# A planned order of work across four engines, written anew: a gated delta-rule layer with a mixture of experts

## The chip, the cores and the metric

One core of a Trainium2 chip. The metric is the device time of one execution in microseconds; all durations below are of one profiled execution. PE is TensorE, DVE is VectorE, ACT is ScalarE, POOL is GpSimd and SP issues the DMAs.

## The reference, cut to what matters

Two residual sublayers on x of 4 x 2048 x 512. The first is a recurrence over tokens with 16 heads of 32 x 32 state each; the second sends each token to one of 16 columns (top 1) and adds a normed result.

```python
q = q / norm(q) / sqrt(DH);  k = k / norm(k)
def step(S, inp):                       # over 2048 tokens
    S = S * a_t[..., None, None]
    kv_mem = einsum('bhd,bhde->bhe', k_t, S)
    delta = (v_t - kv_mem) * beta_t
    S = S + k_t[..., :, None] * delta[..., None, :]
    y_t = einsum('bhd,bhde->bhe', q_t, S)
ctx = rmsnorm(ys) * silu(gate);  x = x + layernorm(ctx @ Wo.T + bo)
logits = similarity(x, col_emb) + sigmoid(gelu(x @ gate_w1 + b1) @ gate_w2 + b2)
# top 1 of 16 columns: gelu(x @ W_cols[e] + b) * weight @ proj_w, layernorms, residual
```

## The kernel before, in words

The tokens are cut into 32 blocks of 64 tokens of each of the 4 sequences (256 rows). A block has two chunks c = 0, 1 of 32 tokens, and a chunk two halves j = 0, 1 of 16. The loop `for b in range(NT + 3)` runs on each engine and works on up to three blocks in one step: `ahead` (projections of block b: q, k, gate, beta, v), `chain` (the recurrence of block b - 1), `after` (output projection, norm and residual of block b - 2, whose router starts), and `late` (logits, choice of column and row slots of block b - 3, from step 3 on). After the loop the experts run over the sorted rows.

Every engine has its own written order, the function `step` in its part. Nothing is reordered at run time: an engine does its list from top to bottom and waits at a semaphore (`take`) where a result of another engine is missing. So what stands behind a waiting instruction waits too.

The recurrence in a chunk: `state_to_u(c)` (PE, L474) multiplies the state S with decayed keys and queries; `solve_half(c, 0)` (DVE, L1131 to L1149) solves 16 tokens in 15 steps of four small operations, `first_half_to_u(c)` (PE, L482) corrects the second half, `solve_half(c, 1)` follows, `change_state(c)` (PE, L496) and `add_to_state` (DVE, L1154) give the new S, and `chunk_to_outputs(c)` (PE, L488) the outputs, which ACT copies out of `u` (L757). The solves need factors: `decay_products(c)` (DVE, L1119, L1122) makes Ak, SP writes Ak to DRAM (L325) and fetches it back spread over partitions (`fetch_pairs`, L339, eight DMAs for each half), and POOL multiplies by beta (`pairs_times_beta`, L978, 7 and 8 instructions). POOL also makes kd (L986), kqd (L967), lax (L992), Sd (L962), ctxT (L998) and the residual sum x1 (L1026).

The router's end: `ranks()` (PE, L558 to L564) sums one-hot rows into a bank of `work`; `rows_of_tokens()` (DVE, L1219 to L1224) reads that bank and makes `slot`; POOL adds the bias to `xfw` (L1012), scatters two times 128 rows (L1014), and goes on with Sd and pairs(1, 1), and then x1. `token_stats(x1, ...)` on DVE follows x1, and it stands ahead of `solve_half(1, 1)` in DVE's list. ACT norms x1 into `xfw` (L717), which PE turns (L452).

All other products of PE go through three PSUM banks, `work`. `TURNS` lists their uses within a step; use number n takes bank n % 3 and waits until the last use of that bank has been read. A use must be issued in the order of the list:

```python
BANK = {use: n % NW for n, use in enumerate(TURNS)}
before = holder.get(BANK[use])
if before:
    pe.wait_ge(s[before[0]], before[1])
```

Four projections (`project`, L435) of one name and half make 4 products of 256 columns; ("qk", n), ("gate", hp), ("beta", hp) and ("v", hp) are uses of 8 products each.

## Time and profile before

| | us |
|---|---|
| median of the three runs shown | 3220.03 |
| the runs | 3233.86, 3220.03, 3213.17 |
| profiled execution, its own time | 3233.86 |
| its span, first to last instruction | 3231.8 |

The profiled execution is 13.8 us above the median. Its span is 2.1 us below its own time. The page gives busy time of PE as 2817.5, DVE 2378.8, POOL 1932.2 and ACT 1662.3 us. Blocks fill the time from about 60 to 2800 us; the experts have the rest.

### The profile page before, as it was taken

How to read it: one execution, taken by the hardware profiler on the slowest of the kernel's cores; microseconds unless marked ns; L12 is line 12 of the kernel's file. 1: busy time of each engine (PE TensorE's matmuls, PEld its weight loads, DVE VectorE, ACT ScalarE, POOL GpSimd, SP SyncE). 2: the span in 40 equal slices, each digit the busy share in tenths (PEclk: the TensorE clock that was granted, in tenths of full speed). 3: DMA queues.
4: the chain of work that ended last, by engine and by line, in shares of the span. 5: the costliest groups of instructions: out<-in, count | busy, mean ns of one | idle time of the engine just before them, and what ended most of it. 6: DMA issues, size and time to landing. Idle time of an engine off the chain costs nothing.

```text
span 3231.8 us, 125104 instructions
## 1 busy us (share of the span) xinstructions
PE 2817.5 (87%) x51176; PEld 2187.3 (68%) x51176; DVE 2378.8 (74%) x10710; ACT 1662.3 (51%) x4105; POOL 1932.2 (60%) x2903
## 2 busy tenths in 40 slices
PE   4889999999999999999999999999999997547774
PEld 3767777777777777777777777777777775324442
DVE  1567777777767777777777777777777777458986
ACT  2335555555555555555555455555555554336664
POOL 0546566665656665666666666666566665317887
PEclk9889999999999999999999999999999998668987
DMA  3455545554554554555555555555455554446773
GB/s 111 113 120 133 125 121 124 128 129 120 130 121 123 129 134 119 122 124 134 126 127 133 129 132 130 130 133 129 120 131 127 130 128 121 122 158 121 126 127 61
DMA packets 349964, 403.81 MB, mean 125 GB/s; under 512 B 31168, under 2 KB 293952, under 8 KB 348880
## 3 DMA queue, kind: packets, MB, share of 16 engines
q1 hardware_dynamic: 332752, 362.10, 45.1%
q0 software_dynamic: 16640, 33.71, 5.6%
q8 instruction: 404, 6.62, 0.9%
q14 instruction: 168, 1.38, 0.2%
HBM read 323.97 MB, written 75.93 MB: 124 GB/s over the span
## 4 chain that ended last, share of the span: by engine, by line
PE 67%; ACT 15%; DVE 8%; issue 7%; POOL 1%; ACTq 1%; DMA 0%; DVEq 0%; POOLq 0%
PE work L435 29%; PE work L528 8%; PE u L474 4%; PE work L536 4%; PE work L444 4%; PE kkq L465 3%; PE su L496 3%; PE u L488 2%; PE u L681 2%; DVE u L1147 2%; PE work L452 2%; DVE Ut L1144 2%; ACT kq L925 2%; PE work L546 1%; ACT qsq L768 1%
## 5 line engine op out<-in xcount | busy, mean ns | idle before, releaser
L978 POOL TENSOR_TENSOR pairs<-pairs,beta 128x240 f32<-128x240 f32 (+14 forms) x1920 | 896.1, 501 | 837.6 <-DMA pairs<-pair_rows 837.6
L435 PE MATMUL work<-xT,w_sb 128*128 128x256 f32 x5120 | 1244.2, 395 | 11.2 <-issue 9.3
L435 PEld LDWEIGHTS work<-xT,w_sb 128*128 128x128 f32 x5120 | 985.3, 197 | 207.4 <-issue 65.0
L1147 DVE TENSOR_TENSOR u<-u,Ut 128x120 f32<-128x120 f32 (+14 forms) x3840 | 714.8, 229 | 0.0
L1144 DVE TENSOR_TENSOR Ut<-pairs,u 128x120 f32<-128x120 f32 (+14 forms) x3840 | 698.0, 221 | 3.0 <-POOL pairs L978 1.5
L1131 DVE TENSOR_TENSOR u<-vT,u 128x128 f32<-128x128 f32 x256 | 62.6, 290 | 348.2 <-PE u L474 334.1
L528 PE MATMUL work<-wo_sb,ctxT 128*128 128x512 f32 x512 | 249.9, 633 | 7.8 <-POOL ctxT L998 4.3
L767 ACT ACTIVATE kq<-work 128x512 f32<-128x512 f32 x128 | 76.4, 597 | 328.5 <-PE work L435 325.6
L681 PEld LDWEIGHTS u<-kq,xfT 128*128 128x128 f32 x640 | 88.8, 213 | 138.4 <-ACT kq L925 134.3
L528 PEld LDWEIGHTS work<-wo_sb,ctxT 128*128 128x128 f32 x512 | 97.1, 200 | 110.9 <-issue 103.9
L1160 DVE TENSOR_TENSOR kq<-kq,qr 128x512 f32<-128x512 f32 x128 | 158.4, 1274 | 16.5 <-ACT qr L775 16.5
L681 PE MATMUL u<-kq,xfT 128*128 128x128 f32 x640 | 103.1, 310 | 69.9 <-ACT kq L925 67.1
L444 PE MATMUL work<-qsq,squares 128*128 128x512 f32 x256 | 143.4, 643 | 15.5 <-ACT qsq L768 13.2
L787 ACT ACTIVATE dec<-dec 128x512 f32<-128x512 f32 x64 | 39.9, 623 | 227.3 <-POOL dec L1008 227.3
L967 POOL TENSOR_TENSOR kqd<-kq,eg 128x1024 f32<-128x1024 f32 x64 | 150.7, 2355 | 10.0 <-DVE kq L1160 10.0
L774 ACT ACTIVATE qr<-work 128x512 f32<-128x512 f32 x128 | 76.7, 599 | 150.3 <-PE work L444 143.7
L474 PEld LDWEIGHTS u<-kqd,S 32*32 32x32 f32 x8192 | 119.5, 106 | 49.1 <-issue 49.1
L465 PE MATMUL kkq<-kq 32*32 32x64 f32 x8192 | 145.8, 230 | 5.3 <-issue 4.5
L1006 POOL TENSOR_TENSOR dec<-dec,xn 128x512 f32<-128x512 f32 x64 | 81.3, 1270 | 107.7 <-DVE xn L1262 107.7
L465 PEld LDWEIGHTS kkq<-kq 32*32 32x32 f32 x8192 | 133.6, 115 | 17.4 <-issue 15.5
L474 PE MATMUL u<-kqd,S 32*32 32x64 f32 x8192 | 131.3, 216 | 15.6 <-issue 15.6
L482 PE MATMUL u<-Ak,delT 16*32 16x16 f32 x8192 | 85.9, 181 | 48.7 <-issue 32.3
(237 smaller groups left out, 5269.6 us busy)
## 6 DMA issues: line engine op xcount, KB each, us to landing
pairs<-pair_rows SPq DMA_DIRECT2D x512, 256.0 KB, 3.5
pairs<-pair_rows SPq DMA_DIRECT2D x512, 224.0 KB, 3.6
xt<-in_x SPq DMA_DIRECT2D x66, 256.0 KB, 4.1
pair_rows<-Ak SPq DMA_DIRECT2D x64, 256.0 KB, 2.5
x<-in_x SPq DMA_DIRECT2D x64, 256.0 KB, 4.7
out<-x SPq DMA_DIRECT2D x64, 256.0 KB, 3.3
wo_sb<-xs_rows SPq DMA_DIRECT2D x30, 258.0 KB
w_sb<-in_w_in SPq DMA_DIRECT2D x1, 5120.0 KB, 14.9
```

Source lines behind the costliest of these rows:

```text
L435: mm = pe.matmul(w[:, half * BT:(half + 1) * BT], w_sb[:, f, j * D + hg * P:j * D + (hg + 1) * P], xT[:, f, :], start=(f == 0), stop=(f == ...
L444: pe.matmul(w, blk1, qsq[n % 2][:], start=True, stop=True).then_inc(s["ss_full"], 1)
L465: on_tiles(lambda g, q, q_half: pe.matmul(kkq[q, g], kq[q, g, c, 0, :], kq[q, g, c].rearrange("p a t -> p (a t)"), start=True, stop=True))\
L474: on_tiles(lambda g, q, q_half: pe.matmul(u[q, g].rearrange("p a t -> p (a t)"), S[q, g, :], kqd[c][q, g].rearrange("p a t -> p (a t)"), s ...
L528: mm = pe.matmul(w, flat(ctxT[:, hg * B + tb * BL:hg * B + (tb + 1) * BL, :]), wo_sb[:, hg, :], start=(hg == 0), stop=(hg == KD - 1))
L536: mm = pe.matmul(w[:, n * BT:(n + 1) * BT], gw1_sb[:, f, n * P:(n + 1) * P], xfT[:, f, :], start=(f == 0), stop=(f == KD - 1))
L681: mm = pe.matmul(m_hp[m % 2], wcur[m % 2][:, f, :], xsT[m % 2][:, f, :], start=(f == 0), stop=(f == KD - 1))
L967: link(nc.gpsimd.tensor_tensor(kqd[c][:], kq[:, :, c], eg[:, :, c * C:(c + 1) * C].unsqueeze(2).to_broadcast([P, G, 2, C]), ALU.mult), "kq ...
L978: ins = nc.gpsimd.tensor_tensor(a, a, beta[:, :, t:t + WID[t0]], ALU.mult)
L1144: link(v.tensor_tensor(Ut[:, g, 0:n], pr[:, g], uk[:, g, at:at + 1].to_broadcast([P, G // 2, n]), ALU.mult), behind=1)
L1147: link(v.tensor_tensor(uk[:, g, at + 1:at + 1 + n], uk[:, g, at + 1:at + 1 + n], Ut[:, g, 0:n], ALU.subtract), f"pairs_free{j}" if i and t ...
L1160: link(v.tensor_tensor(unit(kq, hp)[:, :, :, 1 - j, :], unit(kq, hp)[:, :, :, 1 - j, :], per_chunk(qr[n][:]), ALU.mult), "kq_ready")
```

## The change

The lists of all four engines are written in another order, and `TURNS` with them. Every operation with its shape stays, and SP's list is the same. In the diff, `take` is a wait for a semaphore.

```diff
--- before.py
+++ after.py
@@ -52,9 +52,9 @@
 
 
 TURNS = [
-    ("xT", 0), ("rms", 0), ("xT", 1), ("rms", 1), ("logits",), ("qk", 0), ("ss", 0), ("qk", 1), ("qk", 2), ("G", 0),
-    ("G", 1), ("ss", 1), ("wo", 0), ("wo", 1), ("rank",), ("qk", 3), ("ss", 2), ("gate", 0), ("ss", 3), ("gate", 1),
-    ("beta", 0), ("beta", 1), ("xfT", 0), ("v", 0), ("xfT", 1), ("hid",), ("v", 1),
+    ("xT", 0), ("xT", 1), ("rms", 0), ("rms", 1), ("logits",), ("qk", 0), ("qk", 1), ("ss", 0), ("qk", 2), ("ss", 1),
+    ("G", 0), ("G", 1), ("wo", 0), ("wo", 1), ("rank",), ("ss", 2), ("qk", 3), ("gate", 0), ("ss", 3), ("gate", 1),
+    ("beta", 0), ("beta", 1), ("xfT", 0), ("xfT", 1), ("v", 0), ("hid",), ("v", 1),
 ]
 BANK = {use: n % NW for n, use in enumerate(TURNS)}
 BANK["alpha",] = BANK["logits",]
@@ -567,16 +567,14 @@
 
             def step(p, chain, after, ahead, late):
 
+                if chain:
+                    state_to_u(0)
                 if ahead:
                     take(pe, "xn_ready", TB)
                     turn("xT", xn, 0)
+                    turn("xT", xn, 1)
                 if after:
                     outputs_squares_sum(0)
-                if chain:
-                    state_to_u(0)
-                if ahead:
-                    turn("xT", xn, 1)
-                if after:
                     outputs_squares_sum(1)
                 if late:
                     gate_logits(0)
@@ -584,23 +582,23 @@
                 if chain:
                     key_products(1)
                 if ahead:
-                    project("qk", 0, 0, 0)
                     take(pe, "xT_ready", 2)
                     log_alpha(0, late)
                     log_alpha(1, late)
+                    project("qk", 0, 0, 0)
                     project("qk", 0, 0, 1)
                 if chain:
                     first_half_to_u(0)
                 if ahead:
-                    squares_sum(0)
                     project("qk", 0, 1, 0)
                     project("qk", 0, 1, 1)
+                    squares_sum(0)
                     project("qk", 1, 0, 0)
+                    project("qk", 1, 0, 1)
+                    squares_sum(1)
                     take(pe, "lax_ready")
                     decays(0)
-                    project("qk", 1, 0, 1)
                     decays(1)
-                    squares_sum(1)
                 if chain:
                     change_state(0)
                 if after:
@@ -610,16 +608,15 @@
                     chunk_to_outputs(0)
                 if after:
                     output_projection(1)
+                if chain:
+                    state_to_u(1)
                 if late:
                     ranks()
                 if ahead:
+                    squares_sum(2)
                     project("qk", 1, 1, 0)
-                if chain:
-                    state_to_u(1)
-                if ahead:
-                    squares_sum(2)
+                    project("qk", 1, 1, 1)
                     project("gate", 4, 0, 0)
-                    project("qk", 1, 1, 1)
                     project("gate", 4, 0, 1)
                     squares_sum(3)
                     project("gate", 4, 1, 0)
@@ -631,16 +628,15 @@
                     project("beta", 3, 0, 1)
                     take(pe, "kq_ready", 4)
                     key_products(0)
+                if ahead:
                     project("beta", 3, 1, 0)
+                    project("beta", 3, 1, 1)
                 if after:
                     take(pe, "xf_ready", TB)
                     turn("xfT", xfw, 0)
-                if ahead:
-                    project("beta", 3, 1, 1)
+                    turn("xfT", xfw, 1)
+                if ahead:
                     project("v", 2, 0, 0)
-                if after:
-                    turn("xfT", xfw, 1)
-                if ahead:
                     project("v", 2, 0, 1)
                 if chain:
                     change_state(1)
@@ -830,25 +826,25 @@
                     link(nc.scalar.activation(alog[:, 2, :], alog[:, 0, :], ACT.Abs))
                     link(nc.scalar.activation(alog[:, 2, :], alog[:, 2, :], ACT.Exp, scale=-1.0))
                     nc.scalar.activation(alog[:, 3, :], alog[:, 2, :], ACT.Ln, bias=1.0).then_inc(s["la_l_ready"], 1)
+                if late:
+                    take(act, "lg_ready")
+                    nc.scalar.activation(lt[:, 1], lt[:, 1], ACT.Exp, scale=-1.0).then_inc(s["sig_ready"], 1)
+                if ahead:
                     take(act, "kt_ready", 2, free=2)
                     take(act, "kqd_ready", 2, free=2)
                     copy_and_square(0)
                     copy_and_square(1)
                     inverse_norm(0)
                     copy_and_square(2)
+                    inverse_norm(1)
                     take(act, "kd_ready", 2, free=2)
                     copy_decays(0, 1 - p)
-                    inverse_norm(1)
                     copy_decays(1, 1 - p)
                 if late:
-                    take(act, "lg_ready")
-                    nc.scalar.activation(lt[:, 1], lt[:, 1], ACT.Exp, scale=-1.0).then_inc(s["sig_ready"], 1)
                     take(act, "d_ready")
                     nc.scalar.activation(lt[:, 3], lt[:, 2], ACT.Exp).then_inc(s["e_ready"], 1)
                 if after:
                     take(act, "ctx_raw", 2)
-                if ahead:
-                    pair_decays(0)
                 if chain:
                     copy_outputs(0)
                 if ahead:
@@ -859,6 +855,7 @@
                     token_norm(y_rn, y_mv)
                     norm_tokens(y, y, y_rn, "zn_ready")
                 if ahead:
+                    pair_decays(0)
                     pair_decays(1)
                     copy_gate(p, 0)
                     inverse_norm(3)
@@ -875,8 +872,8 @@
                     if chain:
                         take(act, "vb_free")
                         take(act, "pr_ready", 8)
+                    beta_sigmoid(0)
                     gate_tanh(p, 0)
-                    beta_sigmoid(0)
                     gate_tanh(p, 1)
                     beta_sigmoid(1)
                 if after:
@@ -888,13 +885,13 @@
                     take(act, "hid_full")
                     for n in range(HID // P):
                         link(nc.scalar.activation(hT[n], bank("hid")[:, n * BT:(n + 1) * BT], ACT.Gelu, bias=gb1_sb[:, n:n + 1]), "h_ready")
+                load_ln_exp()
+                if chain:
+                    copy_outputs(1)
                 if ahead:
                     take(act, "gate_used", 2)
                 if chain:
-                    copy_outputs(1)
                     square_outputs(0)
-                load_ln_exp()
-                if chain:
                     square_outputs(1)
                 if ahead:
                     copy_values(1)
@@ -981,17 +978,16 @@
             def step(p, chain, after, ahead, late, added):
 
                 if chain:
+                    decay_state(p, 0)
+                    decay_k_and_q(1)
+                    pairs_times_beta(0, 1)
                     for c in range(NC):
                         take(pool, "kt_ready")
                         link(nc.gpsimd.tensor_tensor(kd[c][:], kd[c][:], dec[:, :, c * C + C - 1:c * C + C].to_broadcast([P, G, C]),
                                                      ALU.mult), "kd_ready")
-                    decay_k_and_q(1)
-                    pairs_times_beta(0, 1)
                 if ahead:
                     take(pool, "la_ready")
                     nc.gpsimd.tensor_copy(lax, la[:].unsqueeze(3).to_broadcast([P, TB, H, DH])).then_inc(s["lax_ready"], 1)
-                if chain:
-                    decay_state(p, 0)
                 if after:
                     for hp in range(2):
                         take(pool, "ctx_raw")
@@ -1232,17 +1228,16 @@
                     take(dve, "uk_full")
                     solve_half(0, 0)
                     decay_products(1)
+                if after:
+                    normed_outputs(0)
+                    normed_outputs(1)
                 if ahead:
                     alpha_argument()
                 if late:
                     take(dve, "c_ready")
                     logits_of_columns()
-                if after:
-                    normed_outputs(0)
                 if ahead:
                     log_alpha()
-                if after:
-                    normed_outputs(1)
                 if chain:
                     take(dve, "corr_full")
                     solve_half(0, 1)
@@ -1254,23 +1249,24 @@
                     output_rows(0)
                 if chain:
                     add_to_state()
-                if late:
-                    weigh_columns()
                 if ahead:
                     for hp in range(2):
                         take(dve, "g_copied")
                         link(v.transpose(gT[hp], flat(unit(dec, hp))), "gT_ready")
+                if late:
+                    weigh_columns()
                 if after:
                     token_stats(y, y_mv, 0, "y_mv_ready")
+                if ahead:
+                    next_tokens_stats()
+                if after:
                     output_rows(1)
                     token_stats(y, y_mv, 1, "y_mv_ready")
-                if ahead:
-                    next_tokens_stats()
+                if chain:
+                    take(dve, "uk_full")
+                    solve_half(1, 0)
                 if late:
                     rows_of_tokens()
-                if chain:
-                    take(dve, "uk_full")
-                    solve_half(1, 0)
                 if ahead:
                     scale(1)
                     scale(2)
@@ -1283,15 +1279,14 @@
                     take(dve, "dec_ready", 2)
                 if chain:
                     take(dve, "corr_full")
-                    solve_half(1, 1, {4: lambda: decay_products(0)} if ahead else {})
+                    solve_half(1, 1, {PARTS[1]: lambda: decay_products(0)} if ahead else {})
                 elif ahead:
                     decay_products(0)
                 if ahead:
                     gate_values(p, 0)
+                    gate_values(p, 1)
                 if chain:
                     add_to_state()
-                if ahead:
-                    gate_values(p, 1)
 
             dve.wait_ge(loaded, ALL)
             link(v.memset(eps6[:], 1e-6))
```

PE, in a step with all four parts, from the ranks to the first gate product. Before (work0 to work2 are the three banks, L435 the projections, L474 `state_to_u(1)`):

```order
L558 MATMUL work2<-ohs,squares 128x32 [waits ss_read,oh_ready]
L561 MATMUL work2<-ohs,squares 128x16
L564 MATMUL work2<-ohs,squares 128x16 x2
L435 MATMUL work0<-xT,w_sb 128x256 [waits wo_read]
L435 MATMUL work0<-xT,w_sb 128x256 x3
L474 MATMUL u<-kqd1,S 32x64 [waits S_ready,uq_free,kqd_ready]
L474 MATMUL u<-kqd1,S 32x64 x63
L444 MATMUL work1<-qsq0,squares 128x512 [waits wo_read,q_sq_ready]
L435 MATMUL work2<-xT,w_sb 128x256 [waits rank_read]
L435 MATMUL work2<-xT,w_sb 128x256 x3
L435 MATMUL work0<-xT,w_sb 128x256 x4
L435 MATMUL work2<-xT,w_sb 128x256 x4
```

After:

```order
L474 MATMUL u<-kqd1,S 32x64 [waits S_ready,uq_free,kqd_ready]
L474 MATMUL u<-kqd1,S 32x64 x63
L558 MATMUL work2<-ohs,squares 128x32 [waits eg_ready,oh_ready]
L561 MATMUL work2<-ohs,squares 128x16
L564 MATMUL work2<-ohs,squares 128x16 x2
L444 MATMUL work0<-qsq0,squares 128x512 [waits wo_read,q_sq_ready]
L435 MATMUL work1<-xT,w_sb 128x256 [waits wo_read]
L435 MATMUL work1<-xT,w_sb 128x256 x7
L435 MATMUL work2<-xT,w_sb 128x256 [waits rank_read]
L435 MATMUL work2<-xT,w_sb 128x256 x7
```

`state_to_u(1)` moved ahead of the ranks, the third sum of squares ahead of the fourth qk product, and the wait `rank_read` is still that of the first gate product. In both, bank 2 goes from rank to gate 0.

DVE, around the third solve (`uk_full` stands at its first instruction, slot is made by the last of the five small steps). Before:

```order
L1107 BN_STATS stats<-xt 128x6 [waits dve_step]
L1108 BN_AGGR x_mv<-stats 128x2 [waits dve_step]
L1219 TENSOR_TENSOR lt<-work2,rows 128x32 [waits rank_full]
L1221 TENSOR_TENSOR rows<-rows,work2 128x16 [waits dve_step]
L1222 TENSOR_TENSOR lt<-lt,oh 128x32
L1223 TENSOR_REDUCE slotf<-lt 128x2 [waits dve_step]
L1224 CAST slot<-slotf 128x2 [waits dve_step]
L1131 TENSOR_TENSOR u<-vT,u 128x8x16 [waits uk_full]
...
L1149 STREAM_TRANSPOSE delT1<-u 128x512 [waits pairs_free0]
L1160 TENSOR_TENSOR kq<-kq,qr1 128x16x32 [waits q_r_ready]
L1160 TENSOR_TENSOR kq<-kq,qr2 128x16x32 [waits q_r_ready]
```

After (old L1107 is L1103, L1131 is L1127, L1149 is L1145, L1219 is L1215):

```order
L1103 BN_STATS stats<-y 128x6 [waits wo_read]
L1104 BN_AGGR y_mv<-stats 128x2 [waits dve_step]
L1127 TENSOR_TENSOR u<-vT,u 128x8x16 [waits uk_full]
...
L1145 STREAM_TRANSPOSE delT1<-u 128x512 [waits pairs_free0]
L1215 TENSOR_TENSOR lt<-work2,rows 128x32 [waits rank_full]
L1217 TENSOR_TENSOR rows<-rows,work2 128x16 [waits dve_step]
L1218 TENSOR_TENSOR lt<-lt,oh 128x32
L1219 TENSOR_REDUCE slotf<-lt 128x2 [waits dve_step]
L1220 CAST slot<-slotf 128x2 [waits dve_step]
L1156 TENSOR_TENSOR kq<-kq,qr1 128x16x32 [waits q_r_ready]
L1156 TENSOR_TENSOR kq<-kq,qr2 128x16x32 [waits q_r_ready]
```

The five small steps moved from ahead of the solve to behind it; the solve's 60 and more instructions are cut here.

PE, the end of a step. Before:

```order
L435 MATMUL work0<-xT,w_sb 128x256 [waits ss_read]
L435 MATMUL work0<-xT,w_sb 128x256 x3
L452 MATMUL work1<-squares,xfw 128x128 [waits gate_read,xf_ready]
L452 MATMUL work1<-squares,xfw 128x128 x3
L435 MATMUL work0<-xT,w_sb 128x256 x4
L435 MATMUL work2<-xT,w_sb 128x256 [waits beta_read]
L435 MATMUL work2<-xT,w_sb 128x256 x3
L452 MATMUL work0<-squares,xfw 128x128 [waits beta_read]
L452 MATMUL work0<-squares,xfw 128x128 x3
L435 MATMUL work2<-xT,w_sb 128x256 x4
L496 MATMUL su<-delT1,kd1 32x32 [waits kd_ready,delT_ready]
L496 MATMUL su<-delT1,kd1 32x32 x63
```

After:

```order
L435 MATMUL work0<-xT,w_sb 128x256 [waits ss_read]
L435 MATMUL work0<-xT,w_sb 128x256 x7
L452 MATMUL work1<-squares,xfw 128x128 [waits gate_read,xf_ready]
L452 MATMUL work1<-squares,xfw 128x128 x3
L452 MATMUL work2<-squares,xfw 128x128 [waits beta_read]
L452 MATMUL work2<-squares,xfw 128x128 x3
L435 MATMUL work0<-xT,w_sb 128x256 [waits beta_read]
L435 MATMUL work0<-xT,w_sb 128x256 x7
L496 MATMUL su<-delT1,kd1 32x32 [waits kd_ready,delT_ready]
```

The first value product moved from bank 2, ahead of the second turn of `xfw`, to bank 0 behind it; the bank it now takes is freed by the second read of beta.

## Rows read from the trace of the kernel before

**Rows 1.** The page: the span and the first line of its part 1.

```profile
span 3231.8 us, 125104 instructions
...
PE 2817.5 (87%) x51176; PEld 2187.3 (68%) x51176; DVE 2378.8 (74%) x10710; ACT 1662.3 (51%) x4105; POOL 1932.2 (60%) x2903
```

**Rows 2.** Timeline of PE, ranks of b = 3 and b = 31: start us, us, instruction.

```profile
310.93 0.30 PE L558 MATMUL work<-ohs,squares 128*128 128x32 f32 x2
...
2673.74 0.30 PE L558 MATMUL work<-ohs,squares 128*128 128x32 f32 x2
```

**Rows 3.** Timeline of PE, one block from 1609 to 1695 us.

```profile
1609.84 0.66 PE L452 MATMUL work<-squares,xfw 128*128 128x128 f32 x4 [2.00 <-ACT xfw L717]
1610.33 5.31 PE L435 MATMUL work<-xT,w_sb 128*128 128x256 f32 x16
...
1617.73 1.29 PE L496 MATMUL su<-delT,kd 32*32 32x32 f32 x128
...
1627.46 0.60 PE L452 MATMUL work<-squares,xn 128*128 128x128 f32 x4
...
1628.85 1.99 PE L474 MATMUL u<-kqd,S 32*32 32x64 f32 x128
...
1658.49 3.70 PE L528 MATMUL work<-wo_sb,ctxT 128*128 128x512 f32 x8
...
1685.22 0.24 PE L482 MATMUL u<-Ak,delT 16*32 16x16 f32 x4 [1.94 <-issue]
...
1694.91 3.62 PE L435 MATMUL work<-xT,w_sb 128*128 128x256 f32 x16
```

**Rows 4.** Busy us in a stretch; the granted clock is the number behind POOL.

```profile
1611.00:1614.00 3.00, 3.00 (x9) 2.44 (x8) 3.00 (x26) 2.93 (x6) 0.00 (x0) 0.54 0.49 119
```

**Rows 5.** Timeline of DVE in the same block.

```profile
1630.98 0.49 DVE L1131 TENSOR_TENSOR u<-vT,u 128x128 f32<-128x128 f32 x2 [8.87 <-PE u L474]
...
1645.78 0.49 DVE L1131 TENSOR_TENSOR u<-vT,u 128x128 f32<-128x128 f32 x2 [0.41 <-PE u L482]
...
1662.73 0.68 DVE L1182 TENSOR_TENSOR y<-work,bo_sb 128x512 f32<-128x512 f32 x1
...
1671.16 0.17 DVE L1224 CAST slot<-slotf 128x2 int32<-128x2 f32 x1
1671.65 0.49 DVE L1131 TENSOR_TENSOR u<-vT,u 128x128 f32<-128x128 f32 x2 [0.32 <-PE u L474]
...
1680.91 0.72 DVE L1149 STREAM_TRANSPOSE delT<-u 128x512 f32<-128x512 f32 x1
...
1687.75 0.47 DVE L1131 TENSOR_TENSOR u<-vT,u 128x128 f32<-128x128 f32 x2
```

**Rows 6.** Timeline of POOL behind slot: first and last before the last pairs.

```profile
1671.41 2.36 POOL L1012 TENSOR_TENSOR xfw<-xfw,pb_sb 128x1024 f32<-128x1024 f32 x1 [0.76 <-DVE slot L1224]
...
1681.35 2.48 POOL L1026 TENSOR_TENSOR x<-x,y 128x512 f32<-128x512 f32 x2
```

**Rows 7.** Timeline of ACT at the block's end: x1's norm, table load, second beta.

```profile
1688.45 0.28 ACT L736 ACTIVATE nsc<-x_mv,eps 128x2 f32<-128x2 f32 x1
...
1692.77 1.28 ACT L712 ACT_TABLE_LOAD   x1
...
1697.47 0.72 ACT L812 ACTIVATE beta<-beta,half 128x512 f32<-128x512 f32 x1
```

**Rows 8.** SP's issues, and then the landing of the loads of xt.

```profile
1609.24 0.38 SPq L325 DMA_DIRECT2D pair_rows<-Ak  x1
...
1645.77 11.50 SPq L339 DMA_DIRECT2D pairs<-pair_rows  x8
...
DMA to landing us min/median/max: 3.4/4.1/6.0
```

**Rows 9.** Timeline of DVE in step b = 32.

```profile
2767.78 0.72 DVE L1149 STREAM_TRANSPOSE delT<-u 128x512 f32<-128x512 f32 x1
...
2771.66 0.46 DVE L1131 TENSOR_TENSOR u<-vT,u 128x128 f32<-128x128 f32 x2
```

6 lines of the change are left out of this document (3 added, 3 removed).

## The prediction

> **What bounds the kernel now.** I read the page first: the profiled execution has a span of 3231.8 us, and PE is busy for 87% of it [rows 1]. The views by stretch say the same of the 32 blocks in the middle, so the question is what one block costs. The product of ranks occurs once in every block from the fourth on, in steps b = 3 to 34; between b = 3 and b = 31 it starts at 310.93 and 2673.74 us, so 28 periods take 2362.8 us and one takes 84.4 us [rows 2]. Then I read the timeline of PE over one block, call for call [rows 3]: PE has no long wait; the reader should see that it is fed almost without a break. Its largest regular wait is 2.00 us for `xfw`, and there is one break of about 2 us per block at changing places that nothing in the profile releases (here 1.94 us before L482). The 16 products behind the wait for `xfw` take 5.31 us where the same 16 take 3.62 us a block later [rows 3], and the granted clock of that stretch is 0.54 of full speed, that is mostly 1.2 instead of 2.4 GHz [rows 4]. The Trainium skill (TensorE: Matmul & The Clock Gate, on HAM oscillation) says in its words that waiting makes PE start the next piece cold; the trace agrees here, and the price used below is the 1.7 us between the two rows.
>
> DVE, POOL and ACT all have idle time, but DVE's four solves, POOL's factors and the DMA of the pairs form a chain around the block that is nearly as long. So an order that makes PE wait for this chain at a new place can make the chain the bound. I therefore walk the new order along it. S is the moment at which PE is done with the last value product and a new block begins; in this block of the old trace S is 1627.46, where the first transpose of `xn` starts [rows 3]. Old line numbers are used throughout.
>
> **The change, part by part.** No instruction is added or removed; PE's steady block has the same products. All cost is in waits.
>
> (a) Start of the block. PE now issues `state_to_u(0)` (1.9 us) first; before it stood behind four transposes and a sum of squares and started at 1628.85 [rows 3], 1.4 us after S. So DVE's first solve starts at S+2.1, against 1630.98 = S+3.5 [rows 5]. Its four operands (S, kqd, the free half of u, beta) are all ready then. A solve takes 9.3 us to its last transpose and 0.7 for that (1671.65 to 1680.91, 0.72 [rows 5]), 10.0 with it. The DVE work between the first two solves is the same, 3.9 us, plus about 0.5 for the round trip to ACT for the logarithm, which both normed outputs no longer cover. Solve (0,1) starts at S+16.4, against 1645.78 = S+18.3 [rows 5]; in the old order it waited for PE, now PE has delivered at about S+15. Gain so far 1.9 us.
>
> (b) PE arrives at `change_state(0)` at about S+25 and waits 1.3 us for that solve's transpose (S+26.3). This and the first output projection (1.2 us by the rows of su, and 3.7 us, start 1658.49 in the old trace [rows 3]) bring DVE to `output_rows(0)` at S+31.3. Old start: 1662.73 = S+35.2 [rows 5]. 3.9 us are gained up to here. The DVE work from there to the third solve is 7.3 us (1662.73 to 1671.65, 8.9, less 0.93 for the ranks' five small steps and 0.7 of waits). The third solve starts at S+38.7 against S+44.1, since `state_to_u(1)` now comes ahead of ranks and qk 3. It ends at S+48.7, 5.4 us early.
>
> (c) Here the lead is lost. `rows_of_tokens`, which stood ahead of the third solve (last step 1671.16 [rows 5]), now stands behind it. It does two things. It releases bank 2 of work, which the first gate product takes next: PE reaches that product at S+42.6, and the release comes at S+49.1, a stop of 6.5 us. And its `slot` starts POOL's tail: bias, two scattered rows, Sd, seven factors, two residual sums, which run without a break from 1671.41 to 1683.83, that is 12.4 us [rows 6]. In the old order slot came at 1671.3 = S+43.9. Now it comes at S+49.7, so x1 is ready at S+62.2. Before, the solve hid this tail; now DVE has only 4.5 us of scales beside it. The last statistics end near S+63.1 and the fourth solve starts there, against 1687.75 = S+60.3 [rows 5]. PE's stop does not add to this, since PE is done with the correction by S+60 even at half clock.
>
> (d) End of the block. ACT needs 4.3 us from x1's statistics to xfw (1688.45 to 1692.77), and 4.3 us from there to the second beta read (1692.77 to 1697.47, less a wait of 0.4) [rows 7]. The order of tanh and beta sums to the same. With the banks as renumbered the first value product takes the bank that this read frees, so it starts at S+63.1+8.6 = S+71.7; before it took another bank and went first. Behind it PE has v 0, 16 products of 3.5 us in all (the second row above, 3.62, less the overlap of its end), and then su, hidden, outputs and v 1, which take 9.7 us from 1617.73 to 1627.46 [rows 3]. New S at 84.9 us. PE waits some 2 us ahead of v 0, as in the old trace ahead of xfT, and now the slow products are on the path: 0 to 1.7 us, taken as 1.5, since nearly every such wait in the old trace has them behind it. That gives 86.4. The sudden breaks of PE are 2 us and more, but only about a third of the block is PE's on this path: of the 2.5 us by which the old mean of 84.4 stands above its clean blocks (about 82), I take 0.6. Forecast period 87.0, so 2.6 us more in each of the 29 blocks b = 3 to 31, 75 us.
>
> (e) POOL at the start: kd and lax go behind the factors of (0,1). The factors of (0,1) are bound by their DMA, which ends some 13 us behind that of (0,0) for the same eight fetches as the 11.50 us below [rows 8]. So kd is ready at about S+21 and needed at S+26; lax at S+23 and needed at S+23.5. Nothing, but within 1 us of something. (f) `decay_products(0)` moves from step 4 to step 7 of the fourth solve: 1.8 us later for Ak(0), less a wait for PE of up to 1.25. From its write (1609.24) to the fetch of (1,0) SP needs 36.5 us, the fetch takes 11.50 [rows 8], and xt lands 4.1 us after its issue [rows 8]: about Ak+51 to 52. DVE wants xt at S+35. Ak(0) is ready at S+69.2, 17 us ahead of the next S, so this lands at S+34 to S+35. Nothing, if the period is 86 or more; up to 1 us otherwise. (g) ACT's moved copies, pair decays and squares go into its idle time, 0 each; copying the outputs early lets `state_to_u(1)` go at once, which is in (b).
>
> (h) Tail: in step b = 32 nothing else hides POOL's 12.4 us. There the third solve's transpose started at 2767.78 and the fourth solve at 2771.66 [rows 9]. Now it starts at 2768.5+0.9+12.4+1.0 = 2782.8, 11 us later. Steps 1 and 2 have no ranks and gain by (a) and (b) about 3 us each, -6. The mixture of experts is untouched, 0.
>
> Sum: 75+11-6 = +80 us, on the profiled execution's 3233.9 us 3314 us. The median of the runs shown is 13.8 lower, 3220.0, so 3300 us.
>
> **Rivals.** *Nothing lost*: the ranks' delay eats just the lead. If v 0 runs at full clock and breaks of PE are hidden, the period is 84.9, +0.5, 14 us in 29 blocks, and with the ends (+5) 3239 us. For it: all parts of the chain are measured; against: the stretch at 0.54 [rows 4] behind a wait of 2.00 us. *Faster*: the tail of POOL does not decide, because DVE gets to the ranks in time for PE to stay the bound. This needs POOL's tail to end at S+57 or earlier. Then the wait for xfw goes, worth 2.0 us alone and 3.7 with the slow products behind it; with 2.9 a block that is -84 us, 3136 us. It decides once slot comes before S+44; against it stands the program order, in which a solve of 10 us lies ahead. *The loop of DMA*: Ak(0) is later, and factors, kd, lax and xt follow it around. Each loop is 84 to 85 us by (e) and (f), so breaks in any of them add up instead of hiding. One to two more us a block, price +45, 3345 us. *The change does nothing*, because PE's order is the same in effect: the renumbered banks and moved ranks exclude it, so it has no more than a part of the second case.
>
> **How the numbers follow.** Forecast (chain over slot, 3300) 0.55, with its own range 3265 to 3330; the loop of DMA 0.2; nothing lost 0.15; faster 0.1, of which the full 84 us is the far end. The range reaches into nothing lost and the DMA case: 3225 to 3365. One per cent, 32 us, is about what a measurement can tell from no change. Slower by more: 0.55+0.2 and a little of the third case, 0.77; within it 0.14; faster 0.09.
>
> **What would show it.** In the profile after: a wait of PE of 5 to 7 us ahead of the first gate product for the ranks' read; POOL's xfw sum about 5 us later from the block's start and running into the fourth solve's wait; DVE waiting 5 to 8 us for POOL's x1 in every block, where it waited for none; ranks 86 to 88 us apart. DVE's wait for `state_to_u(0)` should shrink by a few us. The prediction is wrong if PE is still without that wait, or if ranks are 84 us or less apart. If DVE waits for pairs (L1144 behind L978) or for xt, the loop of DMA is right.

## The result, and the profile after

| | before | after |
|---|---|---|
| median of 4 runs each, us | 3222.74 | 3474.93 |
| the runs, us | 3213.17 to 3233.86 | 3465.81 to 3475.79 |
| ratio, 95% interval | | 1.0775 [1.0735, 1.0815] |
| profiled execution, its own time / its span | 3233.86 / 3231.8 | 3470.64 / 3468.3 |
| mean granted clock of PE | 0.939 | 0.909 |

The change costs 7.8%, 252 us. The forecast was 80 us, with the right sign and the right wait, and a third of the size; the time lies outside the range. Rows of the page of the changed kernel that answer to [rows 1], and two of its costliest groups (line, engine, operation, out<-in, count | busy us, mean ns of one | idle before, releaser):

```profile
span 3468.3 us, 125046 instructions
PE 2887.7 (83%) x51176; PEld 2252.4 (65%) x51176; DVE 2583.5 (74%) x10710; ACT 1662.8 (48%) x4105; POOL 1913.3 (55%) x2903
L435 PE MATMUL work<-xT,w_sb 128*128 128x256 f32 x5120 | 1327.8, 418 | 201.5 <-DVE rows L1217 151.6
L1156 DVE TENSOR_TENSOR kq<-kq,qr 128x512 f32<-128x512 f32 x128 | 346.0, 2724 | 137.3 <-ACT qr L771 137.3
```

The third line is the wait that was forecast: PE's projections wait 151.6 us in all for the ranks' read. The fourth is one that was not. The 128 scales of q and k on DVE, the same instructions on the same data, took 158.4 us before, 1274 ns each, and take 346.0 us now, 2724 ns each. That is 5.9 us more in each block, and the reader should notice that it hides in *busy* time: no list of waits shows it.

The time is in the blocks. The ranks of b = 3 and b = 31, on PE (start us, duration us; the answer to [rows 2]):

```profile
301.13 0.41 PE L558 MATMUL work<-ohs,squares 128*128 128x32 f32 x2
...
2897.89 0.41 PE L558 MATMUL work<-ohs,squares 128*128 128x32 f32 x2
```

28 periods take 2596.8 us, 92.74 each, against 84.39: 8.35 us a block more, 234 us in 28 periods. Up to the first ranks the new kernel is 9.8 us faster (301.13 against 310.93), and from the last ranks shown to the end of the span it needs 570.4 against 558.1 us, 12.3 more. The three make the difference of the spans, 236.5 us.

One block on PE, from a start of the block to the next, as in [rows 3] (the brackets give the idle time before and who ended it):

```profile
1562.97 1.99 PE L474 MATMUL u<-kqd,S 32*32 32x64 f32 x128
...
1603.66 3.62 PE L435 MATMUL work<-xT,w_sb 128*128 128x256 f32 x16
1612.01 6.33 PE L435 MATMUL work<-xT,w_sb 128*128 128x256 f32 x16 [4.73 <-DVE rows L1217]
1618.17 1.02 PE L444 MATMUL work<-qsq,squares 128*128 128x512 f32 x2
...
1638.18 5.20 PE L435 MATMUL work<-xT,w_sb 128*128 128x256 f32 x16 [1.62 <-ACT beta L807]
1643.31 1.29 PE L496 MATMUL su<-delT,kd 32*32 32x32 f32 x128
...
1653.04 1.99 PE L474 MATMUL u<-kqd,S 32*32 32x64 f32 x128
```

PE stops 4.73 us for the ranks' read, and the 8 gate products behind it (16 records) take 6.33 us instead of 3.62. Windows of this stretch (us, PE, PEld, DVE, ACT and POOL busy, granted clock, DMA share, GB/s) show the clock at its lower level, as [rows 4] did in the old kernel:

```profile
1609.00:1612.00 3.00, 0.00 (x0) 0.00 (x0) 2.93 (x22) 2.84 (x10) 0.00 (x0) 0.75 0.52 107
1612.00:1615.00 3.00, 2.99 (x7) 2.45 (x8) 2.93 (x5) 1.64 (x3) 2.44 (x1) 0.50 0.00 0
1615.00:1618.00 3.00, 3.00 (x10) 2.38 (x10) 0.83 (x1) 0.00 (x0) 2.42 (x3) 0.61 0.23 88
```

So the stop is paid twice: 4.7 us of waiting, and 2.7 us of slow products. The sum of squares behind those products feeds, through ACT's inverse norm, the fourth scale on DVE. DVE in the same block, against [rows 5]:

```profile
1610.95 0.72 DVE L1145 STREAM_TRANSPOSE delT<-u 128x512 f32<-128x512 f32 x1
...
1612.31 0.17 DVE L1220 CAST slot<-slotf 128x2 int32<-128x2 f32 x1
1612.39 3.44 DVE L1156 TENSOR_TENSOR kq<-kq,qr 128x512 f32<-128x512 f32 x2
1620.58 7.23 DVE L1156 TENSOR_TENSOR kq<-kq,qr 128x512 f32<-128x512 f32 x1 [4.76 <-ACT qr L771]
1627.74 0.68 DVE L1103 BATCH_NORM_STATS2 stats<-x 128x6 f32<-128x512 f32 x1
...
1629.50 0.47 DVE L1127 TENSOR_TENSOR u<-vT,u 128x128 f32<-128x128 f32 x2
```

And POOL, against [rows 6]:

```profile
1612.56 2.72 POOL L1008 TENSOR_TENSOR xfw<-xfw,pb_sb 128x1024 f32<-128x1024 f32 x1 [9.79 <-DVE slot L1220]
...
1618.04 1.07 POOL L959 TENSOR_TENSOR Sd<-S,eg_end 128x512 f32<-128x512 f32 x1
1619.06 4.00 POOL L975 TENSOR_TENSOR pairs<-pairs,beta 128x240 f32<-128x240 f32 x7
1623.03 2.48 POOL L1022 TENSOR_TENSOR x<-x,y 128x512 f32<-128x512 f32 x2
1625.48 2.92 POOL L975 TENSOR_TENSOR pairs<-pairs,beta 128x128 f32<-128x128 f32 x8
```

Read the two together. POOL starts at slot, as forecast, and x1 is ready at 1625.51. DVE could take x1's statistics then. But it stands in the fourth scale, which began at 1620.58 inside POOL's seven factors and is not done until 1627.74, in the middle of the next eight. The fourth solve starts 4.0 us behind x1, where the forecast had 0.9. In the mean of the 20 blocks between 600 and 2500 us it is 3.8, and the fourth scale takes 7.2 us in the mean.

### The profile page after: what moved, and what is told of

Read it like the earlier page. It is cut to its first block, busy times and chain, and to the rows that moved or that the text cites. A ratio compares the mean times of both kernels' runs of the same rounds, so it can differ in the third digit from the quotient of the medians.

```text
span 3468.3 us, 125046 instructions
## 1 busy us (share of the span) xinstructions
PE 2887.7 (83%) x51176; PEld 2252.4 (65%) x51176; DVE 2583.5 (74%) x10710; ACT 1662.8 (48%) x4105; POOL 1913.3 (55%) x2903
## 4 chain that ended last, share of the span: by engine, by line
PE 53%; DVE 26%; ACT 11%; issue 4%; DMA 2%; POOL 1%; ACTq 1%; SPq 0%; DVEq 0%; POOLq 0%
PE work L435 23%; DVE kq L1156 6%; DVE u L1143 5%; DVE Ut L1140 5%; PE work L528 5%; PE work L536 3%; DVE stats L1103 3%; PE u L474 3%; PE work L444 2%; PE su L496 2%; PE u L677 2%; PE kkq L465 2%; PE work L504 2%; PE u L488 2%; DMA pairs<-pair_rows 1%
## 5 line engine op out<-in xcount | busy, mean ns | idle before, releaser
L435 PE MATMUL work<-xT,w_sb 128*128 128x256 f32 x5120 | 1327.8, 418 | 201.5 <-DVE rows L1217 151.6
L975 POOL TENSOR_TENSOR pairs<-pairs,beta 128x240 f32<-128x240 f32 (+14 forms) x1920 | 870.4, 489 | 936.8 <-DMA pairs<-pair_rows 936.7
L435 PEld LDWEIGHTS work<-xT,w_sb 128*128 128x128 f32 x5120 | 1061.6, 211 | 433.9 <-DVE rows L1217 163.2
L1140 DVE TENSOR_TENSOR Ut<-pairs,u 128x120 f32<-128x120 f32 (+14 forms) x3840 | 689.1, 216 | 3.7 <-POOL pairs L975 2.4
L1156 DVE TENSOR_TENSOR kq<-kq,qr 128x512 f32<-128x512 f32 x128 | 346.0, 2724 | 137.3 <-ACT qr L771 137.3
L1127 DVE TENSOR_TENSOR u<-vT,u 128x128 f32<-128x128 f32 x256 | 61.8, 287 | 320.2 <-PE u L474 292.3
L1008 POOL TENSOR_TENSOR xfw<-xfw,pb_sb 128x1024 f32<-128x1024 f32 x32 | 85.9, 2684 | 359.1 <-DVE slot L1220 359.1
L474 PEld LDWEIGHTS u<-kqd,S 32*32 32x32 f32 x8192 | 121.2, 106 | 55.6 <-issue 55.5
L474 PE MATMUL u<-kqd,S 32*32 32x64 f32 x8192 | 135.0, 216 | 17.9 <-issue 17.7
L465 PE MATMUL kkq<-kq 32*32 32x64 f32 x8192 | 132.4, 219 | 20.8 <-DVE kq L1156 19.9
L465 PEld LDWEIGHTS kkq<-kq 32*32 32x32 f32 x8192 | 121.4, 107 | 35.2 <-DVE kq L1156 30.8
L797 ACT ACTIVATE silu<-work 128x512 f32<-128x512 f32 x64 | 38.1, 596 | 208.4 <-PE work L435 208.4
L1150 DVE TENSOR_TENSOR S<-Sd,su 128x512 f32<-128x512 f32 x64 | 44.0, 688 | 113.8 <-PE su L496 112.8
```

Of the source, the lines that this page charges most:

```text
L435: mm = pe.matmul(w[:, half * BT:(half + 1) * BT], w_sb[:, f, j * D + hg * P:j * D + (hg + 1) * P], xT[:, f, :], start=(f == 0), stop=(f == ...
L465: on_tiles(lambda g, q, q_half: pe.matmul(kkq[q, g], kq[q, g, c, 0, :], kq[q, g, c].rearrange("p a t -> p (a t)"), start=True, stop=True))\
L474: on_tiles(lambda g, q, q_half: pe.matmul(u[q, g].rearrange("p a t -> p (a t)"), S[q, g, :], kqd[c][q, g].rearrange("p a t -> p (a t)"), s ...
L975: ins = nc.gpsimd.tensor_tensor(a, a, beta[:, :, t:t + WID[t0]], ALU.mult)
L1140: link(v.tensor_tensor(Ut[:, g, 0:n], pr[:, g], uk[:, g, at:at + 1].to_broadcast([P, G // 2, n]), ALU.mult), behind=1)
L1156: link(v.tensor_tensor(unit(kq, hp)[:, :, :, 1 - j, :], unit(kq, hp)[:, :, :, 1 - j, :], per_chunk(qr[n][:]), ALU.mult), "kq_ready")
```

## The experiments

Ratios are to the kernel before on the same chip. "Period" is the mean distance of the ranks from b = 3 to b = 31 in the profiled execution (before 84.39, after 92.74). No run leaves out a part of the computation; those with `fill` add products whose result nobody reads.

**Which move costs the time.** In the first run all of the change stays except that `rows_of_tokens()` stands ahead of the third solve again. In the second the kernel before gets that one move alone.

```diff
+                if late:
+                    rows_of_tokens()
                 if chain:
                     take(dve, "uk_full")
                     solve_half(1, 0)
-                if late:
-                    rows_of_tokens()
```

> The changed kernel with one thing undone: rows_of_tokens stands ahead of the third solve again. Theory 1 (this move starts POOL's tail late and holds PE's bank): nearly all of the loss goes, a block takes 82 to 85 us instead of 92.7, the whole 3180 to 3250 us. Theory 2 (the other moves, kd and lax late on POOL, decay_products at step 7, the first value product behind beta, cost most): it stays above 3350 us.

Measured: 3223.06 us, 0.9992 [0.9965, 1.0019], period 84.73.

> The kernel before with this one move alone: rows_of_tokens behind the third solve. Theory 1: slot comes 10 us later and so does the fourth solve, a block takes 91 to 94 us, the whole 3420 to 3500 us. Theory 2: under 3340 us.

Measured: 3575.9 us, 1.1082 [1.1038, 1.1126], period 95.76; the expectation of 3420 to 3500 us was too low. PE's wait for the ranks' read has grown from 5.2 to 9.3 us a time (stretch from 600 to 2500 us; waits: total, times, longest). The first line is of the changed kernel, the second of this run:

```profile
PE work L435 <- DVE rows L1217: 104.3, 20, 6.5
PE work L435 <- DVE rows L1221: 186.3, 20, 9.3
```

It follows that the one move makes all of the loss. The other moves cost nothing without it, and with it they save over a quarter of its price. The traces suggest why: with them the third solve starts at S+40.5 in the mean, without them at S+46.3. In this run the loss can be put down to slot's own lateness: slot comes 11.4 us later behind the ranks than in the kernel before, and the period is 11.4 us longer. The three scales behind slot take 5.2 us here, not much above the 4.5 of the kernel before. So what follows on the scales is an account of the changed kernel, and not of every order with late ranks.

**Does PE's stop matter by itself?** The forecast said that it doesn't. Here gate 0 takes a bank that is free early. The edit has a cost: gate 1 now waits 2.6 us in each block for ACT's read of gate 0.

```diff
+BANK["gate", 0], BANK["ss", 3], BANK["gate", 1] = 0, 1, 0
```

> The changed kernel, with gate 0, ss 3 and gate 1 in banks 0, 1, 0, so that PE no longer waits for the ranks' read; slot is as late as before. If PE's stop itself costs (through the late fourth scale on DVE and through half clock): DVE does the fourth scale before POOL's tail is dense, the fourth solve starts 2 to 4 us earlier and a block takes 88 to 90 us, 3340 to 3400 us. If only slot counts and x1 sets the fourth solve: under 1 us a block, above 3440 us.

Measured: 3389.28 us, 1.0513 [1.0467, 1.0559], period 89.91. DVE of this run:

```profile
1666.92 4.05 DVE L1157 TENSOR_TENSOR kq<-kq,qr 128x512 f32<-128x512 f32 x3
1678.81 0.69 DVE L1104 BATCH_NORM_STATS2 stats<-x 128x6 f32<-128x512 f32 x1 [7.84 <-POOL x L1023]
```

The three scales now come in a row ahead of POOL's dense part and take 4.05 us, not 3.44 and 7.23. DVE then waits 7.84 us for x1, which is the picture that the prediction had drawn of the new kernel. Without the stop the loss falls from 7.8% to 5.1%, from 252 to 169 us, so the stop had a price of its own, of a third of the whole. The fourth solve starts 14.1 us behind slot in the mean, and not 17.0.

**Is it the scale, or the slow products ahead of it?** In the next run PE's stop stays, and only the fourth scale's operand is changed: ACT leaves the inverse norm in its PSUM bank, and DVE reads it there, so that the instruction has one operand in SBUF instead of two.

```diff
-    ... per_chunk(qr[n][:]), ALU.mult), "kq_ready")
+    ... per_chunk(bank("ss", 3) if n == 3 else qr[n][:]), ALU.mult), "kq_ready", hold=n == 3)
```

> The changed kernel, where ACT writes the fourth inverse norm into its PSUM bank and DVE's fourth scale reads it there, so that it has one input in SBUF and not two. If the 7 us of that scale come from sharing SBUF's port with POOL's tail: it takes under 1.5 us, the fourth solve starts 2 to 3 us earlier, a block 89 to 91 us, 3370 to 3420 us. If it is long for another reason, it stays at 6 us or more and the time within 1% of 3475.

Measured: 3374.64 us, 1.0448 [1.0404, 1.0493], period 89.88. DVE and POOL of this run:

```profile
1661.89 0.69 DVE L1161 TENSOR_TENSOR kq<-kq,work 128x512 f32<-128x512 f32 x1 [4.52 <-ACT work L773]
1665.81 0.69 DVE L1108 BATCH_NORM_STATS2 stats<-x 128x6 f32<-128x512 f32 x1 [3.24 <-POOL x L1027]
```

```profile
1660.57 3.98 POOL L980 TENSOR_TENSOR pairs<-pairs,beta 128x240 f32<-128x240 f32 x7
```

The scale starts at nearly the same place, 1.3 us into the seven factors (1.5 in the changed kernel), and takes 0.69 us instead of 7.23. And now DVE waits 3.24 us for x1, since it is early. The Trainium skill (SBUF — State Buffer, Who interferes with whom) says that a DVE instruction with two inputs in SBUF and a GpSimd instruction that reads SBUF contend, that one with a single SBUF input doesn't, outside the two-port modes, and that issue order decides who blocks. This run agrees on which instructions are hit: 0.69 us with one input in SBUF, 7.23 with two. The wait of 7.23 us was longer than one instruction of POOL, however, as a factor takes 0.57 us here: the scale sat through some four factors, both sums and most of the next eight factors. Why it didn't get in between two of them is not shown.

**Both at once.** The two edits together:

> The changed kernel with both the other banks and the fourth scale reading PSUM. Each alone took a block from 92.7 to 89.9 us. If they remove the same thing (the fourth scale, late behind PE's stop, meets POOL's dense tail; either breaks it), the two together gain almost nothing over one: 3360 to 3395 us. If they are separate costs, they add: 87 us a block, 3290 to 3320 us.

Measured: 3393.14 us, 1.0486 [1.0437, 1.0535], period 90.25. They don't add. Removing the stop helps because it moves the scale ahead of POOL's factors, and reading PSUM helps because it makes that place harmless. They are two cures of one loss.

**POOL's tail.** What remains should be slot, POOL's tail and x1. Here Sd and the seven factors, which don't need slot and take 5 us, go ahead of the wait for it; in the second run gate 0 has the free bank too.

```diff
+                if chain:
+                    decay_state(p, 1)
+                    pairs_times_beta(1, 1, (0,))
                 if late:
                     take(pool, "slot_ready")
```

> The changed kernel, POOL's Sd and the seven factors of pairs (1,1) ahead of its wait for slot, in the 10 us that POOL waits there. The ranks stay late. Then x1 is ready 8 us behind slot and not 13. If only the end of POOL's tail sets the fourth solve, it starts 5 us earlier and a block takes 87 to 88 us, 3310 to 3350 us. If PE's stop and the late fourth scale bind beside it, only the port conflict goes: 2 to 3 us, 89.5 to 90.5 us, 3370 to 3400 us.

Measured: 3369.14 us, 1.0423 [1.0371, 1.0475], period 89.48. POOL's sum and DVE's fourth scale of this run (slot at 1653.96):

```profile
1661.56 2.93 POOL L1022 TENSOR_TENSOR x<-x,y 128x512 f32<-128x512 f32 x2 [1.93 <-DMA xs_rows<-xfw,slot]
1661.68 1.69 DVE L1156 TENSOR_TENSOR kq<-kq,qr 128x512 f32<-128x512 f32 x1 [4.21 <-ACT qr L771]
```

The tail got only 2.6 us shorter in the mean (10.4 us from the sum for `xfw` to x1, not 13.0), as POOL now waits for the scattered rows to land. And the edit does a second thing: with the factors gone the fourth scale takes 1.0 us in the mean and not 7.2, so a part of this gain is that of the two runs above.

> Both edits together: other banks so that PE doesn't wait for the ranks' read, and POOL's work ahead of slot; the ranks are still behind the third solve. If PE's stop and POOL's tail are the two whole effects of the late ranks: the fourth solve starts 19 to 21 us behind the ranks' product, as in the run with the ranks put back, and a block takes 84 to 86 us, 3210 to 3260 us. If late ranks cost by a third way, it stays above 3300 us.

Measured: 3299.13 us, 1.0216 [1.0172, 1.0261], period 86.55. These two cures do add: -3.3 and -2.8 us a block alone, -6.2 together. So PE's stop costs by a second way too, which shows once the scale is cured: with the shorter tail alone the fourth solve is 5.3 us earlier behind the ranks than in the changed kernel, but su only 3.9, and from the fourth solve to su it takes 16.0 us; without the stop, 13.0. The stop delays PE's own list up to su. The expectation was 3210 to 3260, so it missed: 1.8 us a block above the first run remain.

**The loop of DMA.** POOL's start of the block goes back to its old order, and `decay_products(0)` to step 4.

```diff
-                    solve_half(1, 1, {PARTS[1]: lambda: decay_products(0)} if ahead else {})
+                    solve_half(1, 1, {4: lambda: decay_products(0)} if ahead else {})
```

> The changed kernel with POOL's start (kd, kqd, pairs, lax, Sd) in the old order and decay_products back at step 4 of the fourth solve. The prediction gives both moves 0; its third rival, the loop of DMA, gives 1 to 2 us a block. Without a loop: within 0.5% of the changed kernel, 3460 to 3490 us; with it: 3410 to 3440 us.

Measured: 3469.74 us, 1.0733 [1.0692, 1.0775], period 92.57 against 92.74. This rival falls: those moves are worth nothing that these runs can tell.

**The end of the block.** v 0 goes ahead of both transposes of `xfw`, in the changed kernel and in the first run.

```diff
+BANK["v", 0], BANK["xfT", 0], BANK["xfT", 1], BANK["hid",] = 1, 2, 0, 0
+                    project("v", 2, 0, 0)
+                    project("v", 2, 0, 1)
                 if after:
                     take(pe, "xf_ready", TB)
```

> The changed kernel, with the first value product ahead of both turns of xfw and in bank 1, which has long been free; xfT 0, xfT 1 and the hidden product take banks 2, 0, 0. The chain behind the fourth solve then no longer goes through the second beta read and the slow products behind it, but through that solve's own transpose (11.2 us behind its start). A block loses 2 to 4 us: 88.5 to 91 us, 3350 to 3420 us. If PE's end of the block were not on the path, nothing changes.

Measured: 3460.51 us, 1.0704 [1.0658, 1.075]; 3350 to 3420 was expected, a miss. On PE of this run the waits for `xfw` and beta have gone or shrunk, and another has come:

```profile
1625.77 0.66 PE L453 MATMUL work<-squares,xfw 128*128 128x128 f32 x4 [0.78 <-ACT beta L807]
1628.44 1.93 PE L497 MATMUL su<-delT,kd 32*32 32x32 f32 x128 [2.00 <-DVE delT L1145]
1630.30 4.27 PE L537 MATMUL work<-xfT,gw_sb 128*128 128x256 f32 x16
```

su starts 2.6 us earlier behind the ranks in the mean of the blocks, but now PE waits 2.00 us for that solve directly, and su and the hidden products run slow: from su to the next S it takes 11.7 us in the mean instead of 9.7.

> Ranks put back, and the first value product ahead of both turns of xfw in a free bank. PE no longer waits 2.9 us a block for beta; it may wait for the fourth solve's transpose instead, which ends 31.2 us behind the ranks' product where su starts at 34.8 now. 3 us a block off, 3120 to 3160 us, if the wait isn't only moved with its slow products; as the kernel before if it is.

Measured, v 0 first in the first run's kernel: 3216.92 us, 0.9955 [0.9929, 0.998]; the hoped-for 3120 to 3160 us did not come, and the stretch from su to the next S is as slow as in the run above, 11.6 us. The PSUM operand was put into that kernel too, alone and with v 0 first.

> Ranks put back and the fourth scale reading PSUM. With the ranks back the fourth solve starts 20.0 us behind the ranks' product, of which 6.6 us are scales beside POOL's tail. If DVE's chain sets the end of the block, 2 us a block come off, 3150 to 3190 us; if PE does, with its waits for beta and the slow products behind, nothing, 3205 to 3235 us.

Measured: 3232.85 us, 1.0008 [0.9987, 1.0029].

> All three: ranks back, value product first, fourth scale from PSUM. The fourth solve is 2 us earlier, so PE meets its transpose with little wait: 80 to 82 us a block, 3080 to 3140 us. If a block is bound by PE's own work with its breaks, 3180 us or more.

Measured: 3222.38 us, 0.9972 [0.9943, 1.0]. With ranks back in place the PSUM operand has nothing to cure: the fourth scale takes 0.8 us there in the mean. It is the two scales ahead of it that take long, 5.7 us in the mean of the first run, and this edit doesn't touch them. So the 3080 to 3140 us did not come, but the other case, 3180 us or more.

**Is a wait really paid twice?** What a wait costs beyond itself can be had by filling it with products that PE would not need:

```diff
+            def fill(n):
+                for _ in range(n):
+                    pe.matmul(su[:].rearrange("p g e -> p (g e)")[:, 0:BT], w_sb[:, 0, 0:P], xT[:, 0, :], start=True, stop=True)
...
                     project("qk", 1, 1, 1)
+                    if late:
+                        fill(20)
                     project("gate", 4, 0, 0)
```

> The changed kernel, with 20 products more (128x256 into su, which nothing needs there) ahead of the first gate product: 4.3 us of work in a stop of 5.2. If half clock behind the stop costs: gate 0 takes 3.6 instead of 6 us, ss 3 and the fourth scale come 2 us earlier, a block loses 1.5 to 3 us, 3380 to 3430 us. If not: no gain, 3465 us or more.

Measured: 3473.04 us, 1.0765 [1.0707, 1.0824], clock 0.937. The expectation took a product for half of its 0.43 us, so the filling lasted 8.6 us and outran the stop of 5.2: what the faster products gave was spent on it. Three more had the same fault of size: in the kernel with the other bank (4 and 6 products, 1.7 and 2.6 us, in waits of 1.3 and 1.6), in the kernel before (8 products, 3.4 us, in a wait of 2.0), and in the first run's kernel with v 0 first (8 products ahead of su).

> The kernel of e3 with 4 and 6 such products in PE's waits ahead of xfT 1 and of the first value product. If half clock in the value product costs its 1.7 us: 88 to 88.7 us a block, 3340 to 3365 us against 3389 of e3. If not: 3385 to 3400 us.

Measured: 3378.81 us, 1.05 [1.0454, 1.0546], not to be told from the 1.0513 without the filling.

> The kernel before with 8 such products (1.7 us) in the wait of 2.0 us for xfw. If the slow products behind that wait cost: 1 to 1.7 us in those blocks that have the wait, 3170 to 3200 us. If not: 3215 us or more, as much as 3270 us where the wait was absent and the products only add.

Measured: 3280.6 us, 1.0199 [1.0167, 1.023]. A filling 1.4 us longer than its wait costs more than it gives; and the wait itself stands in 15 of some 22 blocks between 600 and 2500 us (26.9 us in all), while the filling stands in each.

> The kernel of e11 (ranks back, value first) with 8 such products in the wait of 2.0 us ahead of su. If the slow su and hidden products are what ate e11's gain: 1.5 us a block, 3160 to 3185 us, faster than both kernels. If not: 3215 us or more.

Measured: 3213.52 us, 0.996 [0.9929, 0.9992], against 0.9955 without it. From su to the next S it took 9.8 us instead of 11.6 in the mean, but su came 1.8 us later from S.

Then the two with the size mended. 11 products in the stop of the changed kernel:

> The changed kernel with 11 products (4.7 us) in the stop of 5.2 us ahead of gate 0. If the slow products behind the stop cost a second time: gate 0 takes 3.6 us where it took about 6, the fourth scale's inputs come 2 us earlier, but that scale still meets POOL's tail, which is dense until x1 is done; so 0 to 2 us a block, 3410 to 3475 us. If clock does not matter: 3470 to 3490 us.

Measured: 3400.37 us, 1.0548 [1.0503, 1.0593], period 91.0. Nothing useful was added or moved, and the kernel is 2.1% faster than the changed one (1.0548 against 1.0775, the intervals well apart). Its PE, then its DVE:

```profile
1659.40 4.91 PE L431 MATMUL su<-xT,w_sb 128*128 128x256 f32 x22
1664.51 3.72 PE L439 MATMUL work<-xT,w_sb 128*128 128x256 f32 x16 [0.20 <-DVE rows L1223]
```

```profile
1664.81 0.17 DVE L1226 CAST slot<-slotf 128x2 int32<-128x2 f32 x1
...
1670.48 1.69 DVE L1162 TENSOR_TENSOR kq<-kq,qr 128x512 f32<-128x512 f32 x1 [2.14 <-ACT qr L777]
```

The gate products still start with the ranks' read, but take 3.72 us instead of 6.33 (in the mean of the blocks 3.7 instead of 5.9). So the fourth scale starts 5.7 us behind slot and not 8.3, before POOL's seven factors begin at 1671.56, and takes 1.69 us. In the whole stretch the three scales behind slot take 5.5 us a block instead of 10.7. This is the chain of causes in one run: with the stop as long as before, the slow products behind it push the scale into POOL's dense part.

The last is the kernel with ranks back and v 0 first, and 4 products ahead of su:

> The kernel of e11 with 4 such products (1.7 us) in the wait of 2.0 us ahead of su. In e16 su to the next block took 9.8 us against 11.3 in e11, but su started 1.9 us later behind the longer fill. With the short fill su starts where it did in e11 and the 1.5 us stay: 83 us a block, 3165 to 3190 us, faster than both kernels by over 1%. If clock does not matter: 3210 us or more.

Measured: 3193.61 us (12 runs, 3181.72 to 3214.28), 0.9923 [0.9896, 0.9949], period 83.58. PE of this run:

```profile
1662.21 1.89 PE L432 MATMUL su<-xT,w_sb 128*128 128x256 f32 x8
1664.39 1.29 PE L501 MATMUL su<-delT,kd 32*32 32x32 f32 x128 [0.28 <-DVE delT L1151]
1665.60 3.72 PE L541 MATMUL work<-xfT,gw_sb 128*128 128x256 f32 x16
```

It is faster than both kernels, than the one before by 0.8%. What the filling adds to v 0 first is 0.3% by the ratios, whose intervals overlap, so it is not shown. The periods (84.97 and 83.58) differ by more, 1.4 us, but they are of one execution each: that of v 0 first was 8.9 us above the median of its runs, this one 3.9 below.

## Why the prediction was right in its direction and wrong in its size

The step that failed is in (c): the price of the scales beside POOL's tail, and with it the sentence that PE's stop adds nothing. The block shown has no sudden break of PE over 0.7 us, so its steps can be held against the forecast one by one. S is 1562.97, and by the new order `state_to_u(0)` starts there.

| step of the prediction | forecast | in the block shown | mean of 20 blocks |
|---|---|---|---|
| (a) first solve | S+2.1 | S+2.1 | S+2.3 |
| (b) third solve starts | S+38.7 | S+38.8 | S+40.5 |
| (c) slot (its end) | S+49.7 | S+49.5 | S+51.2 |
| (c) fourth solve starts | S+63.1 | S+66.5 | S+68.1 |
| (d) su | S+76.7 | S+80.3 | S+82.7 |
| next S | S+86.4, and 0.6 for breaks: S+87.0 | S+90.1 | S+92.5 |

**(a), (b): right.** The lead of 4 to 5 us over the old order arrived as worked out, 38.8 against 38.7 in the block shown. In the mean of the blocks it is 1.8 us smaller, for the reasons under (d).

**(c), first half: right.** The lead is lost at `rows_of_tokens`, which the first run shows by undoing it. PE's stop was forecast at 6.5 us and is 5.2 in the mean (104.3 us in 20), POOL's tail at 12.4 and is 13.0.

**(c), second half: the step that failed.** It said of the time beside POOL's tail that "now DVE has only 4.5 us of scales beside it" and that "PE's stop does not add to this, since PE is done with the correction by S+60 even at half clock". The second sentence looked at the correction, but what PE's stop delays on this path is the sum of squares for the fourth scale. The first priced the scales at what three of them took in the old order, though there they met POOL at another point. In the new kernel the same three take 10.7 us in the mean, the last one 7.2 alone, and the fourth solve comes 3.4 us late. The runs with the other bank, with the PSUM operand and with the filled stop break this link in three ways and give 2.8, 2.9 and 1.7 us of period back; the first two together give no more than one. A sign that was named failed with it: DVE waiting 5 to 8 us for x1 in every block. It waited for x1 twice in the 20 blocks, 5.5 us in all; its time stood in the scale.

**(d): direction right, size short.** The first value products with a wait ahead of them run slow, as taken, but slower: 5.20 us for 3.62 in the block shown, 6.0 in the mean. (The prediction's "16 products" are 8 products, which stand in the trace as 16 records.) From the fourth solve to su it takes 14.6 us in the mean and was forecast at 13.6.

"I take 0.6" for PE's sudden breaks was about right in kind and too little in sum. The mean of the 20 blocks is 2.4 us above the block shown: 1.7 of it fall between S and the third solve, 0.8 between the fourth solve and su. Breaks that nothing releases are a part: 22.3 us in this stretch, 1.1 a block (in the kernel before 55.3 us, 2.5 a block). Slow products are another. This is the block that begins at 721.09:

```profile
728.62 3.15 PE L465 MATMUL kkq<-kq 32*32 32x64 f32 x128
731.70 3.60 PE L504 MATMUL work<-wa_sb,xT 128*128 128x16 f32 x16
735.13 6.14 PE L435 MATMUL work<-xT,w_sb 128*128 128x256 f32 x16
```

In the block shown the same three groups take 1.99, 1.96 and 3.70 us. The second solve starts at S+21.4 here and at S+16.1 there. So PE is on the path where the forecast took the stretch for DVE's.

Added up by the means: slot is 1.5 us late, the fourth solve 3.5 more behind slot, su 1.0 more behind the solve, and from su to the next S it takes 9.7 us, as forecast. That makes 6.0 us over 86.4, the measured 92.5 within the rounding; the forecast had 0.6 us for it.

**(e), (f): no loss, as forecast.** The DMA rival's test, which undoes these moves, changed the period by 0.2 us. (g) was not tested by itself.

**(h): near.** From the last ranks on +12.3 us was measured against +11, and up to the first ranks -9.8 us against -6.

**The rivals.** "Nothing lost" and "faster" needed slot or POOL's tail earlier than they came. With slot early again, at S+43.0 in the first run, the period is the old one, as in "nothing lost". It isn't shorter than that, however, though "faster" was to decide once slot comes before S+44: the wait for `xfw` is down to 0.5 us there, but PE waits 2.9 us a block for the two reads of beta. v 0 first with the short filling makes the whole 0.8% faster, some 25 us of the 84.

**Left open.** 1.8 us a block remain in the kernel with both the other bank and the shorter tail of POOL over the first run's. Its trace shows DVE waiting 120.2 us for x1 in 22 blocks, 5.5 us each, where the first run's has no such wait, and the fourth solve 2.6 us later behind the ranks. So POOL's tail still sets the fourth solve there; no run takes this last part away. And nothing in the profile releases PE's sudden breaks, so their cause is not known, nor why the products from 728.62 on were slow with no wait of PE ahead of them in that block.

## What to carry to other kernels

When a step is moved behind a long one, list everything that it releases (here a PSUM bank and POOL's whole list), and for each follower ask not only when it starts but beside what it will run. A wait of PE can cost more than its length: here the products behind it were slow, and they delayed what they feed into a place where it met another engine. A loss like that shows as busy time: compare the mean duration of equal groups before and after, as well as the waits.
